# The last attention of a Perceiver-like block: projections with tokens on partitions and head norms along the free axis

## The chip, the cores and the metric

The kernel runs on one core of a Trainium2 chip. The metric is the device time of one execution in microseconds, smaller is better; the profile shows one execution, with the time of every instruction on TensorE, VectorE, ScalarE and GpSimd, and the loads that SyncE issues.

## The reference

Six sublayers are applied one after the other to `x`, 8 samples of 64 tokens of 512 channels (512 tokens): a linear cross attention, an attention and a mixture of experts, then a cross attention, a sliding-window attention (named `d_` in the kernel), and a last block with an attention (`e_`) and a mixture of experts (`m1`). The change touches the attention of the last block:

```
h = rmsnorm(hidden, attn_norm_w)
q = (h @ q_w.T).reshape(B, S, 16, 128)          # B = 8, S = 64
k = (h @ k_w.T).reshape(B, S, 4, 128)
v = (h @ v_w.T).reshape(B, S, 4, 128)
q = apply_rope(rmsnorm(q, q_norm_w))            # norm over the 128 of a head
k = apply_rope(rmsnorm(k, k_norm_w))
...
# rope: x1, x2 = halves of a head
concatenate([x1 * cos - x2 * sin, x2 * cos + x1 * sin], axis=-1)
...
attn = softmax(causal(q @ k.T / sqrt(128))) @ v
hidden = hidden + attn @ o_w.T
```

All is in float32.

## The kernel before

One program, written by hand: each engine has its list of instructions, and they wait for each other on named semaphores. The order of the work is the order of the code of each engine; `wait_ge(S("name"), n)` holds all that is behind it on that engine. The large work area `ARENA` is cut into tiles by offset, and its parts are used again by later sublayers. `PS` is the PSUM with 8 banks of 512 values per partition.

The last attention runs so:

1. *Norm and transposes.* ScalarE sums the squares of a token's row (`rms_rows`, L1044), VectorE scales the rows into `HN6` (L1529). TensorE transposes `HN6` (`rms_turn`, L2070) into banks 0 to 3, ScalarE copies the blocks out with the norm's weights (L1053) into `XNT`, channels on partitions and 512 tokens along the free axis. TensorE waits for all of it (`n_xnT`).
2. *Projections* (`project("e_")`). 20 tiles `m`, 16 for queries and 4 for keys. Each has one head's 128 columns on partitions and the 512 tokens along the free axis: four products with 128x128 weights from `WQ5` or `WK5` (L1990), into bank `m % 4`. ScalarE (`evac`) copies the tile to `QT5` or `KT5` (L994) and squares it into `SQ6` (L998). The norm goes over the partitions here, so TensorE multiplies the squares with a matrix of ones (`squares`, L2018), which leaves the same sum on every partition. ScalarE takes the root (`std6`, L1009) into `RS6`, VectorE the reciprocal of the 128x512 tile (L1537), and scales the tile with it and the norm's weight (L1538).
3. *Rotation.* VectorE multiplies the swapped halves with the sines (L1543, two products of 64 partitions), GpSimd the tile with the cosines (L671) and adds the two (L673, semaphore `e_rope`). `RS6`, `RA6` and `RB6` have two buffers each, so VectorE's rotation of tile `m` waits for GpSimd's sum of `m - 2`.
4. *Values.* Four tiles with tokens on partitions (L2005), copied to `V5`.
5. *Core* (`core("e_", 16, ...)`), once `e_rope` counts 20: scores (L2038), the mask on VectorE, exponential on ScalarE, a scale on GpSimd (L661), transposes (L2028), product with the values (L2047). Then the output projection (L1590), the norm and the mixture of experts.

The sliding-window attention before it uses the same `project` and `evac` with other norms. On SP, the queue of loads, the weights of this attention (`eq`, `ek`, `ev`, `eo`) are loaded while the attention before runs, then `m1gate`, then the first experts' weights (L390), each behind a semaphore.

Of the kernel before, what the change touches and what calls it, by code (L numbers as in the profile page):

```python
# [58 lines left out]
def build(nc, D, out):  # L59
# [12 lines left out]
    with ctx:  # L72
# [32 lines left out]
        hw6, qw6, kw6, fw6 = VEC[:, 52:56], VEC[:, 56:57], VEC[:, 57:58], VEC[:, 58:62]  # L105
# [66 lines left out]
        qws = tiny(16)  # L172
        nm5, l5, rl5 = tiny(4, 4), tiny(4, 4), tiny(4, 4)
# [133 lines left out]
        RS6 = area(23552, 2, 512)  # L307
        RA6 = area(24576, 2, 512)
        RB6 = area(25600, 2, 512)
        NQ = 15  # L310
# [43 lines left out]
        def _(sp):  # L354
# [132 lines left out]
            load(WQ5, "eq", "ld_q")  # L487
            sp.wait_ge(S("proj_k"), 4)
# [7 lines left out]

            expert_weights("m1", 0)
# [14 lines left out]
        def _(pool):  # L512
# [153 lines left out]
            for m in range(20):  # L666
                v = (QT5[:, m, :] if m < 16 else KT5[:, m - 16, :]).rearrange("p (b n) -> p b n", b=B)
                ra = RA6[:, m % 2, :].rearrange("p (b n) -> p b n", b=B)
                rb = RB6[:, m % 2, :].rearrange("p (b n) -> p b n", b=B)
# [10 lines left out]
        def _(act):  # L680
# [306 lines left out]
            def evac(p, lo, hi):  # L987
                for m in range(lo, hi):
                    dst = QT5[:, m, :] if m < 16 else KT5[:, m - 16, :]
                    if m < 16:  # L990
                        act.wait_ge(S("proj_q"), 16 * SECOND[p] + m + 1)
                    else:
                        act.wait_ge(S("proj_k"), 4 * SECOND[p] + m - 15)
                    ins = A(dst, PS[:, m % 4, :], ACT.Copy)  # L994
                    if p == "e_":
                        if m >= 2:
                            act.wait_ge(S("sq_sum"), 2 + m - 1)
                        ins = A(SQ6[:, m % 2, :], PS[:, m % 4, :], ACT.Square)  # L998
                    ins.then_inc(S("proj_out"), 1)
                    if p == "d_" and m == 17:  # L1000
                        all_root(0)
                    if p == "e_" and m >= 1:
                        std6(m - 1)

            def std6(m):
                act.wait_ge(S("sq_sum"), 2 + m + 1)
                if m >= 2:
                    act.wait_ge(S("e_n"), m - 1)
                A(RS6[:, m % 2, :], PS[:, 4 + m % 2, :], ACT.Sqrt, bias=eps6, scale=1.0 / 128).then_inc(S("sq_root"), 1)  # L1009

            def values(p):
                for t in range(TT):
                    if p == "d_" and t == 2:
                        all_root(1)
                    act.wait_ge(S("proj_v"), TT * SECOND[p] + t + 1)
                    A(V5[:, t, :], PS[:, t, :], ACT.Copy).then_inc(S("values_out"), 1)

            evac("d_", 0, 20)
            values("d_")
# [29 lines left out]
            def rms_turn(p, w):  # L1049
                for t in range(TT):  # L1050
                    act.wait_ge(S("n_xt"), before[p] * TT + t + 1)
                    for k in range(KC):
                        ins = A(XNT[:, k, t * P:(t + 1) * P], PS[:, t, k * P:(k + 1) * P], ACT.Copy,  # L1053
# [4 lines left out]
            rms_turn("en", hw6)  # L1058
            evac("e_", 0, 20)
            std6(19)  # L1060
            values("e_")
            core("e_", 16, PB5, PT6)
            rms_rows("fn", XN)
            rms_turn("fn", fw6)
# [6 lines left out]
        def _(dve):  # L1071
# [460 lines left out]
            link(V.tensor_scalar(qws[:, 0:1], qw6, 1.0 / 128 ** 0.5, None, ALU.mult))  # L1532
            for m in range(20):
                v = QT5[:, m, :] if m < 16 else KT5[:, m - 16, :]
# [5 lines left out]
                if m >= 2:  # L1540
                    dve.wait_ge(S("e_rope"), m - 1)
# [688 lines left out]
```

## Time and profile before

| what | us |
|---|---|
| median of 3 runs (2 others: 3055.79, 3062.01) | 3057.39 |
| the profiled execution's own time | 3059.82 |
| its span, first to last instruction | 3058.0 |
| TensorE busy | 2759.7 (90%) |
| VectorE busy | 1313.4 (43%) |
| ScalarE busy | 1101.4 (36%) |
| GpSimd busy | 821.0 (27%) |

The stages of the last block in the trace, by the start and end of TensorE's instructions: norm transposes from 2604.66, projections from 2610.11, core from 2751.91, output projection from 2792.99, next norm's transposes from 2852.08, experts from about 2889, end at 3058.0.

In the rows below PE is TensorE, PEld its loading of weights, DVE is VectorE, ACT ScalarE, POOL GpSimd and SPq the queue of loads. `L1537` is a line of the kernel, "out<-in" names the tiles, "xN" is the number of instructions. A float32 product of 512 columns stands in the trace as two records. What stands in brackets is the idle time before, and who ended it. A group gives: busy us, mean ns of one | idle before it <- who ended it.

### The profile page before, as it was taken

Reading aid. Unit: us, or ns where it says so; the run is one execution under the profiler, and the core shown is the slowest. Engines: PE = TensorE matmul, PEld = TensorE weight load, DVE = VectorE, ACT = ScalarE, POOL = GpSimd, SP = SyncE. Lnnn points to the kernel's source line nnn. Section 1 sums busy time; section 2 is a strip of 40 time slices with the busy share of each in tenths; the row PEclk is TensorE's granted clock in tenths of the full one; section 3 lists DMA queues with packets and bytes.
Section 4 is the critical chain, followed back from the end, with each engine's and each line's share of the span. In section 5 each row is a group of like instructions: output and inputs, shape, how many; then the busy total and the mean of one; then the engine's idle time right before and its main releaser. Section 6 shows DMA issues by size and latency. Waiting matters only on the chain.

```text
span 3058.0 us, 38430 instructions
## 1 busy us (share of the span) xinstructions
PE 2759.7 (90%) x13180; PEld 2000.1 (65%) x13180; DVE 1313.4 (43%) x2566; ACT 1101.4 (36%) x2441; POOL 821.0 (27%) x610
## 2 busy tenths in 40 slices
PE   8999999987579999969799999999998999869677
PEld 5888888874357777738577777777775454325455
DVE  3333333346433333334255446445545262794233
ACT  4555555522111111131254454455434172324111
POOL 3444444410100000044413422341340531342101
PEclk9999999977699999979799999999999999989798
DMA  4222222232413444242111011101103200110422
GB/s 180 90 89 89 89 89 89 90 138 84 172 48 150 166 165 166 107 150 97 60 46 42 28 36 43 38 18 50 36 14 144 104 15 1 55 75 9 162 83 93
DMA packets 62432, 259.73 MB, mean 85 GB/s; under 512 B 7136, under 2 KB 15328, under 8 KB 56688
## 3 DMA queue, kind: packets, MB, share of 16 engines
q1 hardware_dynamic: 59760, 249.83, 22.0%
q0 software_dynamic: 2560, 8.39, 0.8%
q8 instruction: 72, 1.18, 0.2%
q14 instruction: 40, 0.33, 0.0%
HBM read 236.68 MB, written 29.38 MB: 87 GB/s over the span
## 4 chain that ended last, share of the span: by engine, by line
PE 59%; issue 22%; DVE 9%; POOL 7%; ACT 2%; DMA 1%; POOLq 0%; SPq 0%; ACTq 0%; DVEq 0%
PE PS L1634 9%; PE PS L1574 8%; PE PS L1575 8%; PE PS L1576 8%; PE PS L1590 5%; PE PS L1651 5%; POOL ARENA L621 2%; PE PS L1990 2%; DVE ARENA L1537 2%; POOL split L133 2%; POOL ARENA L623 2%; DVE ARENA L1543 2%; PE PS L2047 1%; PE PS L2038 1%; PE PS L1690 1%
## 5 line engine op out<-in xcount | busy, mean ns | idle before, releaser
L1574 PE MATMUL PS<-split 128*128 128x512 f32 (+5 forms) x1716 | 677.3, 395 | 26.6 <-POOL split L133 23.6
L1575 PE MATMUL PS<-split 128*128 128x512 f32 (+5 forms) x1716 | 660.7, 385 | 0.0
L1576 PE MATMUL PS<-split 128*128 128x512 f32 (+5 forms) x1716 | 660.2, 385 | 0.0
L133 POOL TENSOR_TENSOR split<-ARENA,split 128x512 fp32r<-128x512 f32 (+3 forms) x242 | 406.2, 1680 | 910.0 <-ACT split L888 501.4
L1634 PEld LDWEIGHTS PS<-ARENA 128*128 128x128 f32 x1680 | 316.2, 191 | 172.5 <-issue 141.0
L1634 PE MATMUL PS<-ARENA 128*128 x1680 | 395.8, 379 | 35.2 <-DVE ARENA L1166 17.6
L1574 PEld LDWEIGHTS PS<-split 128*128 128x128 f32 (+3 forms) x1716 | 321.2, 187 | 118.9 <-issue 36.6
L1575 PEld LDWEIGHTS PS<-split 128*128 128x128 f32 (+3 forms) x1716 | 321.2, 187 | 69.8 <-issue 6.1
L1576 PEld LDWEIGHTS PS<-split 128*128 128x128 f32 (+3 forms) x1716 | 321.1, 187 | 68.0 <-issue 0.9
L710 ACT ACTIVATE XNT<-PS 128x128 f32<-128x128 f32 (+1 forms) x210 | 57.9, 276 | 560.6 <-PE PS L1634 560.6
L1651 PE MATMUL PS<-ARENA,XNT 128*128 (+1 forms) x420 | 214.9, 594 | 0.0
L1238 DVE SCALAR_TENSOR_TENSOR PS<-PS,ARENA 128x512 f32<-128x512 f32 (+1 forms) x104 | 72.7, 699 | 296.8 <-ACT ARENA L774 296.8
L548 POOL DMA_INDIRECT ARENA<-result_m,SM x16 | 16.3, 1019 | 644.2 <-DMA result_m<-XNT 640.0
L1427 DVE RECIPROCAL XNT<-XNT 128x512 f32<-128x512 f32 (+1 forms) x24 | 70.8, 2949 | 202.6 <-ACT XNT L950 202.6
L1192 DVE TENSOR_TENSOR ARENA<-PS,ARENA 128x512 f32<-128x512 f32 x108 | 74.7, 692 | 191.8 <-PE PS L1651 191.8
L1590 PE MATMUL PS<-ARENA 128*128 128x512 f32 x320 | 140.3, 600 | 8.2 <-DVE ARENA L1266 5.6
L1990 PE MATMUL PS<-XNT,ARENA 128*128 128x512 f32 x320 | 141.9, 596 | 2.5 <-ACT XNT L1053 1.8
L772 ACT ACTIVATE ARENA<-PS 128x512 f32<-128x512 f32 (+1 forms) x104 | 62.2, 598 | 206.9 <-PE PS L1576 206.9
L894 ACT ACTIVATE ARENA<-PS,VEC 128x512 f32<-128x512 f32 (+1 forms) x96 | 60.8, 633 | 189.3 <-PE PS L1576 189.3
L1590 PEld LDWEIGHTS PS<-ARENA 128*128 128x128 f32 x320 | 61.3, 193 | 86.7 <-issue 79.2
L944 ACT ACTIVATE ARENA<-PS 128x512 f32<-128x512 f32 (+1 forms) x88 | 52.4, 595 | 181.8 <-PE PS L1576 181.8
L1990 PEld LDWEIGHTS PS<-XNT,ARENA 128*128 128x128 f32 x320 | 61.1, 192 | 79.9 <-issue 76.7
(288 smaller groups left out, 4061.9 us busy)
## 6 DMA issues: line engine op xcount, KB each, us to landing
ARENA<-in_m0w SPq DMA_DIRECT2D x88, 768.0 KB, 9.7
ARENA<-in_ctx SPq DMA_DIRECT2D x104, 512.0 KB, 3.5
ARENA<-in_m1w SPq DMA_DIRECT2D x24, 768.0 KB, 9.1
ARENA<-in_ctx SPq DMA_DIRECT2D x16, 1024.0 KB, 4.9
sorted_m<-in_zeros SPq DMA_DIRECT2D x2, 3840.0 KB, 24.6
ARENA<-in_ctx SPq DMA_DIRECT2D x8, 640.0 KB, 3.9
ARENA<-sorted_m SPq DMA_DIRECT2D x18, 256.0 KB, 4.2
result_m<-ARENA SPq DMA_DIRECT2D x18, 256.0 KB, 2.0
```

The costliest lines, as they stand in the source:

```text
L133: return eng.tensor_tensor(dst, src, hi.bitcast(F32), ALU.subtract)
L772: A(KM[0:n, s, :], PS[0:n, bank, :], ACT.Relu, scale=-1.0).then_inc(S("unit_activated"), 1)
L1192: ins = V.tensor_tensor(SUMS[p][q], PS[:, i % 2, :], SUMS[p][q], ALU.add)
L1238: V.scalar_tensor_tensor(ps, ps, 0.0, KM[0:n, s, :], ALU.max, ALU.add).then_inc(S("unit_ready"), 1)
L1427: link(V.reciprocal(RS4[:, lo:lo + w], RS4[:, lo:lo + w]))
L1574: M(out, a[0], b[0], start=start, stop=False)
L1575: M(out, a[0], b[1], start=False, stop=False)
L1576: return M(out, a[1], b[0], start=False, stop=stop)
L1590: ins = M(PS[:, bank + t, :], lhs[:, k, t * P:(t + 1) * P], rhs[:, k, :], start=(k == 0), stop=(k == nk - 1))
L1634: ins = M(PS[:, 4 + i % 2, 0:2 * m], XTQ[p][q][:, k, :], WB[p][f][:, 2 * P * k:][:, bass.ds(at, 2 * m)], start=(k == 0), stop=(k == KC - 1))
L1651: M(PS[:, i % 2, :], HIDT[0:m, i % 2, :], WB[p][f][0:m, 1024:][:, bass.ds(at, C)], start=True, stop=True).then_inc(S("unit_used"), 1)
L1990: ins = M(PS[:, m % 4, :], W[:, k, c * P:(c + 1) * P], XNT[:, k, :], start=(k == 0), stop=(k == KC - 1))
```

## The change

Queries and keys are projected like the values, tokens on partitions. There are 24 chunks, for each of four token tiles the keys, four groups of four query heads, and the values (`CHUNKS`; the 20 without values are `QK6`). A chunk is 128 tokens by 512 columns: four products with 128x128 blocks of `XNT` as the weights and 512 columns of `WK5`, `WQ5` or `WV5` moving. ScalarE squares the chunk out of PSUM, VectorE sums over the 128 of each head (128x4), ScalarE takes the root of the four values (`r6`), VectorE the reciprocal, and VectorE scales out of PSUM into `QN6`. The norm's weights lie along the free axis now and are folded into the tables: a new input `qkw` (128x256) is loaded to `W6`, and six small products on VectorE make `COS6` and `SIN6`, with 1/sqrt(128) in those of the queries. The rotation is two products of 4x64 columns on all partitions on VectorE, and product and sum on GpSimd, into `RA6`. TensorE then transposes the four heads of a chunk (`turn`, banks 6 and 7), and ScalarE copies them to `QT5` or `KT5` (`turned`), as the core wants them. The products with ones are gone. The norm's transposes go to banks 4 to 7, and TensorE waits for one token tile's `XNT` at a time. The load of the first experts' weights also waits for the last rotated chunk. `project`, `evac` and `values` serve the attention before alone, unchanged for it.

```diff
@@ SP
             load(WQ5, "eq", "ld_q")
+            load(W6, "qkw", "ld_q")
...
             load(GATE1, "m1gate", "ld_gate")
+            sp.wait_ge(S("e_rope"), 20)
             expert_weights("m1", 0)
@@ GpSimd
-            for m in range(20):
-                v = (QT5[:, m, :] if m < 16 else KT5[:, m - 16, :]).rearrange("p (b n) -> p b n", b=B)
...
-                pool.wait_ge(S("e_n"), m + 1)
-                chain(pool.tensor_tensor(ra, v, cos6.unsqueeze(1).to_broadcast([P, B, SEQ]), ALU.mult))
-                pool.wait_ge(S("e_rb"), m + 1)
-                pool.tensor_tensor(v, ra, rb, ALU.add).then_inc(S("e_rope"), 1)
+            for n, (t, c) in enumerate(QK6):
...
+                cos = COS6[:, c // 4, :].unsqueeze(1).to_broadcast([P, 4, P])
+                if n >= 2:
+                    pool.wait_ge(S("e_qt"), n - 1)
+                pool.wait_ge(S("e_n"), n + 1)
+                chain(pool.tensor_tensor(ra, v, cos, ALU.mult))
+                pool.wait_ge(S("e_rb"), n + 1)
+                pool.tensor_tensor(ra, ra, rb, ALU.add).then_inc(S("e_rope"), 1)
@@ ScalarE
+            def rows6():
+                def turned(n):
...
+                    act.wait_ge(S("e_qt"), n + 1)
+                    A(dst, PS[:, 6 + n % 2, :].rearrange("p (h n) -> p h n", h=4), ACT.Copy).then_inc(S("e_qts"), 1)
+                n = 0
+                for u, (t, c) in enumerate(CHUNKS):
+                    if c == 5:
+                        act.wait_ge(S("proj_v"), TT + t + 1)
+                        A(V5[:, t, :], PS[:, u % 4, :], ACT.Copy).then_inc(S("values_out"), 1)
+                        continue
+                    act.wait_ge(S("proj_q"), 16 + n + 1)
+                    if n >= 2:
+                        act.wait_ge(S("sq_sum"), 2 + n - 1)
+                    A(SQ6[:, n % 2, :], PS[:, u % 4, :], ACT.Square).then_inc(S("proj_out"), 1)
+                    if n >= 3:
+                        turned(n - 3)
+                    act.wait_ge(S("sq_sum"), 2 + n + 1)
+                    A(r6[:, n % 2, :], ms6[:, n % 2, :], ACT.Sqrt, bias=eps6, scale=1.0 / 128).then_inc(S("sq_root"), 1)
+                    n += 1
+                for m in range(n - 3, n):
+                    turned(m)
@@ VectorE
-            for m in range(20):
...
-                link(V.reciprocal(RS6[:, m % 2, :], RS6[:, m % 2, :]))
-                V.scalar_tensor_tensor(v, v, w, RS6[:, m % 2, :], ALU.mult, ALU.mult).then_inc(S("e_n"), 1)
...
+            def scaled(n):
...
+                dve.wait_ge(S("sq_root"), 2 + n + 1)
+                link(V.reciprocal(r6[:, n % 2, :], r6[:, n % 2, :]))
+                if n >= 2:
+                    dve.wait_ge(S("e_rope"), n - 1)
+                V.tensor_tensor(v, src, r6[:, n % 2, :].unsqueeze(2).to_broadcast([P, 4, P]), ALU.mult).then_inc(S("e_n"), 1)
+                dve.wait_ge(S("e_n"), n + 1)
                 for lo, hi in ((0, 64), (64, 0)):
...
+                    ins = V.tensor_tensor(rb[:, :, lo:lo + 64], v[:, :, hi:hi + 64],
+                                          SIN6[:, c // 4, lo:lo + 64].unsqueeze(1).to_broadcast([P, 4, 64]), ALU.mult)
                 ins.then_inc(S("e_rb"), 1)
+            for n in range(len(QK6)):
+                dve.wait_ge(S("proj_out"), 20 + n + 1)
+                V.tensor_reduce(ms6[:, n % 2, :], SQ6[:, n % 2, :].rearrange("p (h n) -> p h n", h=4), AX.X,
+                                ALU.add).then_inc(S("sq_sum"), 1)
+                if n >= 1:
+                    scaled(n - 1)
+            scaled(len(QK6) - 1)
@@ TensorE
-            def squares(m):
...
-                M(PS[:, 4 + m % 2, :], ones, SQ6[:, m % 2, :], start=True, stop=True).then_inc(S("sq_sum"), 1)
...
+                def turn(n):
+                    pe.wait_ge(S("e_rope"), n + 1)
...
+                for u, (t, c) in enumerate(CHUNKS):
+                    if c == 4:
+                        pe.wait_ge(S("n_xnT"), before["en"] * TT + t + 1)
+                    if u >= 4:
+                        t0, c0 = CHUNKS[u - 4]
+                        if c0 == 5:
+                            pe.wait_ge(S("values_out"), TT + t0 + 1)
+                        else:
+                            pe.wait_ge(S("e_n"), QK6.index((t0, c0)) + 1)
+                    w = (WK5 if c == 4 else WV5) if c >= 4 else WQ5[:, :, 512 * c:512 * c + 512]
+                    for k in range(KC):
+                        ins = M(PS[:, u % 4, :], XNT[:, k, t * P:(t + 1) * P], w[:, k, :], start=(k == 0), stop=(k == KC - 1))
+                    ins.then_inc(S("proj_v" if c == 5 else "proj_q"), 1)
+                    if c < 5:
+                        n += 1
+                        if n >= 3:
+                            turn(n - 3)
+                turn(len(QK6) - 2)
+                turn(len(QK6) - 1)
...
             pe.wait_ge(S("values_out"), 2 * TT)
-            pe.wait_ge(S("e_rope"), 20)
+            pe.wait_ge(S("e_qts"), 20)
```

TensorE's instructions at the start of the stage, before: the output projection of the attention before, the norm's transposes, two projections, and from there on a product with ones behind each.

```order
L1590 MATMUL PS<-ARENA 128x512 x64
L2070 MATMUL PS<-CONST,ARENA 128x128 x16
L1990 MATMUL PS<-XNT,ARENA 128x512 x8
L2018 MATMUL PS<-ARENA,CONST 128x512
L1990 MATMUL PS<-XNT,ARENA 128x512 x4
```

The same place after the change: three chunks one after the other, then a turn behind each query or key chunk.

```order
L1625 MATMUL PS<-ARENA 128x512 x64
L2095 MATMUL PS<-CONST,ARENA 128x128 x16
L2125 MATMUL PS<-ARENA,XNT 128x512 x12
L2107 MATMUL PS<-CONST,ARENA 128x128 x4
L2125 MATMUL PS<-ARENA,XNT 128x512 x4
```

The products with ones (L2018) went, the turns (L2107) came, one place later in the row.

TensorE at the end of the stage, before: the last key tile, the values, and the scores (L2038) as the first of the core.

```order
L1990 MATMUL PS<-XNT,ARENA 128x512 x4
L2018 MATMUL PS<-ARENA,CONST 128x512
L2005 MATMUL PS<-ARENA,XNT 128x512 x4
L2018 MATMUL PS<-ARENA,CONST 128x512
L2005 MATMUL PS<-ARENA,XNT 128x512 x12
L2038 MATMUL PS<-ARENA 128x128 x16
```

And after: the last query chunks, the last value chunk behind a turn, and the two last turns just ahead of the scores (L2063).

```order
L2125 MATMUL PS<-ARENA,XNT 128x512 x4
L2107 MATMUL PS<-CONST,ARENA 128x128 x4
L2125 MATMUL PS<-ARENA,XNT 128x512 x4
L2107 MATMUL PS<-CONST,ARENA 128x128 x8
L2063 MATMUL PS<-ARENA 128x128 x16
L2053 MATMUL PS<-CONST,XNT 128x128 x4
```

The value chunks now stand among the others, and between the last of them and the scores there are two turns that wait for GpSimd.

VectorE at the start of the stage, before: the normed rows, then reciprocal, scale and rotation of one tile after the other.

```order
L1527 RECIPROCAL SM<-SM 128x4
L1529 TENSOR_SCALAR ARENA<-XN,SM 128x512 x4
L1532 TENSOR_SCALAR SM<-VEC 128x1
L1537 RECIPROCAL ARENA<-ARENA 128x512
L1538 SCALAR_TENSOR_TENSOR ARENA<-ARENA,SM 128x512
L1543 TENSOR_TENSOR ARENA<-ARENA,CONST 64x512 x2
```

And after: six table products, two reduces, and then per chunk reciprocal, scale, rotation and the reduce of the chunk after the next.

```order
L1548 RECIPROCAL SM<-SM 128x4
L1550 TENSOR_SCALAR ARENA<-XN,SM 128x512 x4
L1556 SCALAR_TENSOR_TENSOR ARENA<-ARENA,CONST 128x128
L1557 SCALAR_TENSOR_TENSOR ARENA<-ARENA,CONST 128x64
L1558 SCALAR_TENSOR_TENSOR ARENA<-ARENA,CONST 128x64
L1556 SCALAR_TENSOR_TENSOR ARENA<-ARENA,CONST 128x128
L1557 SCALAR_TENSOR_TENSOR ARENA<-ARENA,CONST 128x64
L1558 SCALAR_TENSOR_TENSOR ARENA<-ARENA,CONST 128x64
L1578 TENSOR_REDUCE SM<-ARENA 128x4 x2
L1566 RECIPROCAL SM<-SM 128x4
L1569 TENSOR_TENSOR ARENA<-PS,SM 128x512
L1572 TENSOR_TENSOR ARENA<-ARENA 128x4x64 x2
L1578 TENSOR_REDUCE SM<-ARENA 128x4
```

The reciprocal moved from 128x512 to 128x4, the scale takes its tile from PSUM, and the reduce of a later chunk stands ahead of each scale.

## Rows read from the trace of the kernel before

**Rows 1.** The first line of the page.

```profile
span 3058.0 us, 38430 instructions
```

**Rows 2.** The chain of waits, its start, second period and end (start, us, what).

```profile
2619.04 3.37 DVE ARENA L1537
2622.43 0.76 DVE ARENA L1538
...
2625.61 3.36 DVE ARENA L1537
...
2750.51 1.27 POOL ARENA L673
```

**Rows 3.** Groups of instructions from 2600 to 2752, shapes apart (columns as on the page).

```profile
L1537 DVE RECIPROCAL ARENA<-ARENA 128x512 f32<-128x512 f32 x20 | 67.0, 3352 | 13.8 <-ACT ARENA L1009 13.2
L1543 DVE TENSOR_TENSOR ARENA<-ARENA,CONST 64x512 f32<-64x512 f32 x40 | 47.0, 1174 | 1.0
L671 POOL TENSOR_TENSOR ARENA<-ARENA,CONST 128x512 f32<-128x512 f32 x20 | 35.4, 1771 | 137.3 <-DVE ARENA L1538 137.3
...
L673 POOL TENSOR_TENSOR ARENA<-ARENA 128x512 f32<-128x512 f32 x20 | 25.3, 1265 | 13.8 <-DVE ARENA L1543 13.8
...
L998 ACT ACTIVATE ARENA<-PS 128x512 f32<-128x512 f32 x20 | 11.9, 597 | 0.0
...
L1031 ACT ACT_TABLE_LOAD x1 | 1.3, 1283 | 0.0
```

**Rows 4.** Two stretches: length; busy PE, PEld, DVE, ACT, POOL; clock, DMA share, GB/s.

```profile
2619.00:2654.00 35.00, 35.00 (x83) 15.36 (x82) 34.38 (x21) 11.17 (x20) 15.20 (x10) 1.00 0.00 0
2654.00:2737.00 83.00, 62.24 (x131) 24.77 (x129) 81.53 (x52) 21.05 (x39) 38.21 (x25) 0.96 0.00 0
```

**Rows 5.** TensorE in order of time (start, us, line, operation).

```profile
2604.66 3.65 PE L2070 MATMUL PS<-CONST,ARENA 128*128 128x128 f32 x16 [5.57 <-DVE ARENA L1529]
2610.11 7.13 PE L1990 MATMUL PS<-XNT,ARENA 128*128 128x512 f32 x16 [1.80 <-ACT XNT L1053]
...
2617.94 3.60 PE L1990 MATMUL PS<-XNT,ARENA 128*128 128x512 f32 x8
2621.37 1.02 PE L2018 MATMUL PS<-ARENA,CONST 128*128 128x512 f32 x2
2622.23 3.60 PE L1990 MATMUL PS<-XNT,ARENA 128*128 128x512 f32 x8
...
2751.91 5.24 PE L2038 MATMUL PS<-ARENA 128*128 128x128 f32 x32 [15.26 <-POOL ARENA L673]
...
2762.56 0.60 PE L2028 MATMUL PS<-CONST,XNT 128*128 128x128 f32 x4
2762.99 1.02 PE L2047 MATMUL PS<-ARENA 128*128 128x512 f32 x2
```

**Rows 6.** The rotation's half products, L1543: shortest, median, longest, in ns.

```profile
L1543 DVE TENSOR_TENSOR ARENA<-ARENA,CONST x40: 685/1172/1670, 2623.2 to 2748.7; 64x512 f32<-64x512 f32 x40
```

**Rows 7.** Groups of the whole span on VectorE and GpSimd, shapes apart.

```profile
L1502 DVE TENSOR_REDUCE SM<-XNT 128x4 f32<-128x512 f32 x48 | 32.9, 685 | 0.1
...
L1497 DVE TENSOR_TENSOR XNT<-PS,CONST 128x512 f32<-128x512 f32 x16 | 11.0, 690 | 7.4 <-PE PS L2038 7.4
...
L1485 DVE RECIPROCAL SM<-SM 128x4 f32<-128x4 f32 x48 | 8.1, 169 | 2.7 <-ACT XNT L1031 2.7
...
L1111 DVE TENSOR_TENSOR ARENA<-SM 128x256 f32<-128x256 f32 x2 | 0.9, 426 | 0.1
...
L661 POOL TENSOR_TENSOR XNT<-XNT,SM 128x512 f32<-128x512 f32 x48 | 50.0, 1042 | 87.5 <-DVE SM L1485 87.5
```

**Rows 8.** SP, the queue of loads, in order of time.

```profile
2737.05 4.11 SPq L390 DMA_DIRECT2D ARENA<-in_m1w  x8
```

**Rows 9.** Two stretches around 2608 us, columns as in Rows 4.

```profile
2606.00:2608.00 2.00, 2.00 (x11) 1.93 (x10) 0.00 (x0) 2.00 (x9) 0.00 (x0) 0.50 1.10 475
2608.00:2610.00 2.00, 0.31 (x2) 0.00 (x0) 0.00 (x0) 2.00 (x8) 0.00 (x0) 0.96 0.80 344
```

More of the change, by code:

```diff
@@ L306, in build @@
         SQ6 = area(22528, 2, 512)
-        RS6 = area(23552, 2, 512)
+        QN6 = area(23552, 2, 512)
         RA6 = area(24576, 2, 512)
         RB6 = area(25600, 2, 512)
+        W6 = area(35392, 2, P)
+        COS6, SIN6 = area(35648, 2, P), area(35904, 2, P)
+        CHUNKS = [(t, c) for t in range(TT) for c in (4, 0, 1, 2, 3, 5)]
+        QK6 = [x for x in CHUNKS if x[1] < 5]
         NQ = 15
@@ L999, in evac @@
-                    ins.then_inc(S("proj_out"), 1)
-                    if p == "d_" and m == 17:
-                        all_root(0)
[L1002 to L1011, printed above, removed]
+                        act.wait_ge(S("proj_k"), m - 15)
@@ L1012, in values @@
+            def values():
                 for t in range(TT):
-                    if p == "d_" and t == 2:
+                    if t == 2:
                         all_root(1)
-                    act.wait_ge(S("proj_v"), TT * SECOND[p] + t + 1)
+                    act.wait_ge(S("proj_v"), t + 1)
                     A(V5[:, t, :], PS[:, t, :], ACT.Copy).then_inc(S("values_out"), 1)
-            evac("d_", 0, 20)
-            values("d_")
+            evac(0, 20)
+            values()
             def core(p, n, PB, PT):
@@ L1992, in project @@
                     ins.then_inc(S("proj_" + name), 1)
[L1993 removed]
+                    if m == 17:
                         all_squares(0)
[L1995 to L1997 removed]
+                pe.wait_ge(S("ld_v"), 16)
                 for t in range(TT):
[L1999 to L2002 removed]
+                    pe.wait_ge(S("proj_out"), 17 + t)
+                    if t == 2:
                         all_squares(1)
@@ L2063, in _, with rms_turn @@
             to_rows("d_", OT5, WO5, 16)
-            def rms_turn(p):
+            def rms_turn(p, bank):
                 for t in range(TT):
@@ L2069, in rms_turn, with rows6 @@
                     for k in range(KC):
-                        ins = nc.tensor.transpose(PS[:, t, k * P:(k + 1) * P], HN6[:, t, k * P:(k + 1) * P], ident)
+                        ins = nc.tensor.transpose(PS[:, bank + t, k * P:(k + 1) * P], HN6[:, t, k * P:(k + 1) * P], ident)
                     ins.then_inc(S("n_xt"), 1)
-                pe.wait_ge(S("n_xnT"), before[p] * TT + TT)
-            rms_turn("en")
-            project("e_")
+            def rows6():
+                def turn(n):
+                    pe.wait_ge(S("e_rope"), n + 1)
+                    if n >= 2:
+                        pe.wait_ge(S("e_qts"), n - 1)
+                    else:
+                        pe.wait_ge(S("n_xnT"), before["en"] * TT + TT)
+                    for h in range(4):
+                        ins = nc.tensor.transpose(PS[:, 6 + n % 2, h * P:(h + 1) * P], RA6[:, n % 2, h * P:(h + 1) * P], ident)
+                    ins.then_inc(S("e_qt"), 1)
+                n = 0
+                pe.wait_ge(S("ld_q"), 48)
+                pe.wait_ge(S("ld_k"), 32)
+                pe.wait_ge(S("ld_v"), 32)
+                for u, (t, c) in enumerate(CHUNKS):
[5 more added lines that the diff above has]
+                            pe.wait_ge(S("values_out"), TT + t0 + 1)
+                        else:
+                            pe.wait_ge(S("e_n"), QK6.index((t0, c0)) + 1)
[9 more added lines that the diff above has]
+                turn(len(QK6) - 1)
+            rms_turn("en", 4)
+            rows6()
             def score6(i, h):
@@ L2091, in _ @@
             to_rows("e_", OT5, WO5, 16)
-            rms_turn("fn")
+            rms_turn("fn", 0)
+            pe.wait_ge(S("n_xnT"), before["fn"] * TT + TT)
             pe.wait_ge(S("ld_gate"), 32)
```

83 lines of the change are left out of this document (34 added, 49 removed).

## The prediction

> **What bounds the stage now.** I read the chain of waits first, then the groups of instructions in the stage, then the busy times of the engines in a stretch of it, and last the order in time around its start and its end. The profiled execution spans 3058.0 us [rows 1].
>
> The chain of waits through the last attention's projections is one engine. From 2619.04 us to 2750.51, where GpSimd's last sum starts, it names VectorE alone, and it repeats: a reciprocal of 3.37 us, a scale by the norm weight of 0.76 us, the rotation, and the next reciprocal 6.57 us after the one before (2625.61 - 2619.04) [rows 2]. Twenty such periods are 131.4 us. The reader is to see that the reciprocal is of a full 128x512 tile: 20 of them cost 67.0 us at 3352 ns each, half of the period, although a tile holds only one different value per head and token; the squares' sums had been spread over all partitions by a product with a matrix of ones. The two half-height products of the rotation are 40 at 1174 ns [rows 3]. In the stretch 2654 to 2737 VectorE is busy for 81.53 of 83 us, TensorE for 62.24 [rows 4]: TensorE waits. The attention's core starts at 2751.91, when GpSimd has added the last rotated tile (2750.51) [rows 2, 5].
>
> **The change, part by part.**
>
> *Off VectorE:* the 20 wide reciprocals, the 20 scales from SBUF, the 40 half-height products. *Off TensorE:* the 20 products with ones (two records each, 0.86 us per pair, 2622.23 - 2621.37 [rows 5]). *Off ScalarE:* one of its three passes of 512 elements per tile becomes the copy of the transposed tile, the wide root becomes one of four values.
>
> *VectorE per chunk now* (20 query and key chunks; the four value chunks need none). Sum of squares per head: a reduce of 128x512 to 128x4, 685 ns (L1502). Reciprocal of four values: 169 ns (L1485). Scale out of PSUM: a product of 128x512 with one operand in PSUM, 690 ns (L1497) [rows 7]. Rotation: two products of 128x256, 426 ns each (L1111), if nothing is in their way [rows 7]. That is 2.4 us. Something is in their way: of today's 40 half products the shortest took 685 ns and the longest 1670 ns [rows 6], and GpSimd's product beside them 1771 ns, against 1042 ns for its product of the same size in the softmax (L661) [rows 3, 7]. The times fit engines that take turns. GpSimd and the first half start on the same signal; the half runs 0.69 us, GpSimd waits about 0.65 of that and then needs 1771 - 650 = 1.12 us; the second half's 1670 ns are that 1.12 and 0.55 of its own. I take the turns as given: first half 0.43, GpSimd 1.12, second half 0.4, so the pair takes 1.95 us and GpSimd's product 1.5. VectorE's chunk is then 0.69 + 0.17 + 0.69 + 1.95 and about 0.1 between them = 3.6 us. The bounds are 2.4 (no turns) and 5.1 us (both halves at the longest row, 1670 ns).
>
> The Trainium skill, page "SBUF — State Buffer", section "Who interferes with whom", states this as a rule: a VectorE instruction with two SBUF inputs and a GpSimd instruction that reads SBUF exclude each other, the second blocks until the first ends, and a reduce or an instruction with one SBUF input does not take part. The trace agrees for the products (685 and 1670 ns). By the rule only the two products of a chunk meet GpSimd's first; without it a chunk would cost 2.5 us and the end of the stage below would come 1.4 us earlier.
>
> *GpSimd per chunk:* 1.5 for the product, 0.5 for the second half, 1.27 for the sum (L673) [rows 3] = 3.3 us.
>
> *ScalarE per chunk:* one square (597 ns, L998 [rows 3]), one copy of the same size and a small root: under 2 us.
>
> *TensorE.* A projection of 128x512 over four contractions is 8 records in 3.43 us (2621.37 - 2617.94) [rows 5]. All 24 chunks keep that: same moving width, same 128x128 weights, only the operands change sides. 24 x 3.43 = 82.3. A turn of four transposes takes 0.43 us (2762.99 - 2762.56) [rows 5]. Eighteen of the 20 lie ahead of the last projection's end: 7.7. Together 90.1 us. Between two query or key chunks TensorE has 3.86 us of work, and per token tile 5 x 3.86 + 3.43 = 22.7 us, so VectorE or GpSimd would only become the bound from 22.7 / 5 = 4.5 us per chunk. VectorE's 3.6 and GpSimd's 3.3 lie below it. **TensorE becomes the bound.**
>
> *Do the new waits hold TensorE up?* Call E the end of chunk n's projection. The square ends at E + 0.9 (its 0.6, and 0.3 for the hand-over: records end 3.60 - 3.43 = 0.17 behind their cadence, the rest is my allowance); VectorE reduces, and scales chunk n only behind the reduce of n+1 (the order in the code), which ends at E + 3.86 + 1.6; the scaled tile stands at E + 6.4. That frees the PSUM bank, which chunk n+4 wants at E + 12: 5 us spare. Rotation 1.95 and sum 1.27 end at E + 9.7; its turn is queued behind chunk n+3, E + 11.6: 1.9 us spare. This is the tighter wait. Behind it in the queue stands everything of TensorE. It holds while VectorE and GpSimd need less than 1.9 us more than I count.
>
> *The start* moves forward. Today TensorE ends its 16 transposes at 2608.3 and waits until 2610.11 for all four token tiles (2604.66 + 3.65) [rows 5]. The key chunk of the first token tile wants the first four transposes only, long copied by then, and banks 4 to 7 keep the others apart: start 2608.3, 1.8 us earlier. The six table products (128x128 and smaller) lie on VectorE before the first square is there: nothing.
>
> *The end.* Last value chunk ends at 2608.3 + 90.1 = 2698.4; the last query chunk ended 3.86 us before, at Z = 2694.5. From there: square Z + 0.9; reduce Z + 1.6; scale of chunk 18 at Z + 2.5, its rotation until Z + 4.5, its sum until Z + 5.9; scale of chunk 19 at Z + 5.4, its first product waits for that sum, Z + 6.3, GpSimd Z + 7.4, second Z + 7.9, sum Z + 9.2; transposes 0.66, copy 0.6 and hand-overs: the core starts at Z + 10.6 = 2705.1. Today 2751.91. **The difference is 46.8 us.** The ends of this tail by the rows: without turns 1.4 less, with both halves at 1670 ns 3 more.
>
> *The moved loads.* The first expert weights now wait for the last rotated tile instead of the last value projection, since the tables lie in their place. Today they are issued at 2737.05, over 4.11 us [rows 8], 15 us before the core; then about as it starts. Queued behind them on SP are the weights that wait for the output projection, and the sorted rows. Their first use is behind the core and the output projection, over 100 us later: nothing. If that cover were gone, 13 us of lateness would show in full. The one added load (128 KB) stands a whole attention ahead. ScalarE's load of the exponential's table (1283 ns [rows 3]), hidden today, now follows the last copy, while the first exponential waits behind the first scores and two passes of VectorE of 0.69 us each: nothing.
>
> *Everything behind* keeps its instructions and their order, and is taken to move as a block.
>
> **The sum.** 3058.0 - 46.8 = 3011.2 us of span; the profiled execution took 3059.82, so 3013.0 for such a one. The median of the runs shown is 3057.39, 2.4 lower: 3010.6, which I give as 3010.5.
>
> **Rivals.**
>
> *VectorE and GpSimd stay the bound* (0.13). For it: 3.6 against 4.5 us is near, and the new shapes (four pieces of 64) are in no row. Against it: even a full-height product on GpSimd takes 1.77 us, its wait included [rows 3]. With both products at 1670 ns a chunk takes 5.1 us; 20 x 5.1 = 102 from the first square (2612.7), plus 2.5 for sum, turn and copy: core at 2717, saving 35, 3022.5 us.
>
> *TensorE at its lower clock* (0.03), the case of a slower kernel. The granted clock was 0.50 in 2606 to 2608 [rows 9], which is 1.2 of 2.4 GHz, behind the idle time before the transposes. A projection would take 6.86, a turn 0.87 us: 180 us instead of 90, 43 slower than now, 3100. It decides from about half of the records at that clock. Against it: the clock was 0.96 in 2608 to 2610 [rows 9], before the first projection, and 1.00 in 2619 to 2654 with TensorE busy throughout [rows 4], and the new stage leaves it no gap. The Trainium skill, page "TensorE: Matmul & The Clock Gate", section "Part 4: PE-mode transpose", says that the full clock does not engage for transposes, which speaks against a stage with 72 of them between the projections; the trace differs, since the clock rose right behind 16 transposes with nothing else before it.
>
> *Part of it is given back behind the stage* (0.07): weights that land during the core, or a colder start of a later stage. 5 to 8 us, 3017.
>
> *A little more is gained* (0.05): today the first score products run slow (32 records in 5.24 us after 15.26 us of idle [rows 5]; 32 at 0.108 are 3.5). With gaps of only 2 to 3 us before, the core may begin at full clock, and the turns may cost less: 50 saved, 3007.
>
> *No change that can be told* (0.02): the waits form a ring of 6.3 us or more per chunk.
>
> **How the numbers follow.** The forecast has 0.70, its own range 3006 to 3015 (the tail's bounds, and the 2 us by which runs differ). The range 3004 to 3021 takes in the smaller give-back and the larger gain and part of the first rival. Under 0.2% (6 us) a measurement of this kernel can't tell from no change. Faster 0.95, same 0.02, slower 0.03.
>
> **What the profile would show.** Right: TensorE busy for nearly all of 2608 to 2698 at granted clock 1.00, the chain of waits on the projections with VectorE only in the last 10 us; the reduce at 0.69, the reciprocal at 0.17, the scale at 0.69, the pair of products at about 1.9 us, GpSimd's product at 1.5; first score product near 2705; experts unchanged. Wrong: idle time of TensorE before the transposes with GpSimd as its cause (the 1.9 us spare are gone), or before a projection with VectorE's scale; a product pair over 3 us; a granted clock well below 1 in the stage; a core or an expert stage longer than before.

## The result, and the profile after

| | before | after |
|---|---|---|
| median of 4 runs each, us | 3056.6 | 3031.4 |
| all runs, us | 3055.79, 3055.81, 3057.39, 3062.01 | 3031.12, 3031.22, 3031.59, 3032.36 |
| the profiled execution, its span | 3059.82, 3058.0 | 3031.59, 3030.0 |

The ratio is 0.9914, 95% interval 0.9897 to 0.9932. The kernel is faster by 25.2 us, where about 47 were forecast (from 3057.39 to 3010.5), and 3031.4 lies outside the stated range of 3004 to 3021.

First the stage itself, from the norm's transposes to the first scores. Before it took 2751.91 - 2604.66 = 147.25 us [rows 5]. TensorE in order of time in the changed kernel (start, us, line, operation, idle before and its releaser); L2095 are the norm's transposes, L2125 projections, L2107 turns, L2063 scores:

```profile
2606.97 3.65 PE L2095 MATMUL PS<-CONST,ARENA 128*128 128x128 f32 x16 [5.57 <-DVE ARENA L1550]
2610.43 10.48 PE L2125 MATMUL PS<-ARENA,XNT 128*128 128x512 f32 x24
2622.97 0.66 PE L2107 MATMUL PS<-CONST,ARENA 128*128 128x128 f32 x4 [2.05 <-POOL ARENA L683]
2623.46 5.29 PE L2125 MATMUL PS<-ARENA,XNT 128*128 128x512 f32 x8
2628.59 0.60 PE L2107 MATMUL PS<-CONST,ARENA 128*128 128x128 f32 x4
2629.03 3.60 PE L2125 MATMUL PS<-ARENA,XNT 128*128 128x512 f32 x8
2634.25 0.66 PE L2107 MATMUL PS<-CONST,ARENA 128*128 128x128 f32 x4 [1.62 <-POOL ARENA L683]
2634.74 7.03 PE L2125 MATMUL PS<-ARENA,XNT 128*128 128x512 f32 x16
...
2719.37 0.66 PE L2107 MATMUL PS<-CONST,ARENA 128*128 128x128 f32 x4 [1.62 <-POOL ARENA L683]
2722.46 0.66 PE L2107 MATMUL PS<-CONST,ARENA 128*128 128x128 f32 x4 [2.43 <-POOL ARENA L683]
2723.89 6.68 PE L2063 MATMUL PS<-ARENA 128*128 128x128 f32 x32 [0.78 <-ACT ARENA L1014]
```

The stage takes 2723.89 - 2606.97 = 116.92 us: 30.3 less than before, 16.5 more than the 100.4 of the prediction (2705.1 - 2604.66). The brackets show where they are. Ten of the 20 turns wait for GpSimd's sum (L683): the first for 2.05 us, eight for 1.62, and the last one, just ahead of the scores, for 2.43. (The tail is what lies between the last query chunk and the scores.) A chunk's records start at 2629.03 and the turn behind them at 2634.25, 1.79 us behind the 3.43 that a chunk takes. A turn that waited is followed by one that does not wait; where a value chunk stands between, by two of them. The 8 records at 2623.46, behind the first wait, need 5.29 us instead of 3.60; the granted clock is 0.59 in 2623.40 to 2627.40.

Then the groups of the stage (busy us, mean ns of one | idle before, releaser):

```profile
L1572 DVE TENSOR_TENSOR ARENA<-ARENA 128x256 f32<-128x256 f32 x40 | 37.0, 966 | 0.7
...
L681 POOL TENSOR_TENSOR ARENA<-ARENA 128x512 f32<-128x512 f32 x20 | 28.9, 1446 | 117.5 <-DVE ARENA L1569 112.3 <-PE PS L2107 5.2
L683 POOL TENSOR_TENSOR ARENA<-ARENA 128x512 f32<-128x512 f32 x20 | 25.3, 1263 | 8.5 <-DVE ARENA L1572 8.5
L1569 DVE TENSOR_TENSOR ARENA<-PS,SM 128x512 f32<-128x512 f32 x20 | 13.8, 692 | 0.7
L1578 DVE TENSOR_REDUCE SM<-ARENA 128x4 f32<-128x512 f32 x20 | 13.7, 686 | 44.2 <-ACT ARENA L1025 44.1
...
L1566 DVE RECIPROCAL SM<-SM 128x4 f32<-128x4 f32 x20 | 3.4, 168 | 0.0
```

The durations came close to the counted ones: the wide reciprocal of 3352 ns [rows 3] is 168 ns, reduce and scale are 686 and 692, GpSimd's product 1446 (I said 1.5 us), the pair of half products 2 x 966 ns (I said 1.95). TensorE is busy in all of the stage but its waits, at granted clock 1.00 in the long stretch, and VectorE is no longer near full (41.91 of 65 us). Columns as in [rows 4]:

```profile
2654.00:2719.00 65.00, 55.66 (x163) 25.36 (x161) 41.91 (x64) 18.88 (x40) 34.48 (x26) 1.00 0.00 1
2723.90:2725.90 2.00, 2.00 (x9) 2.00 (x10) 0.00 (x0) 1.15 (x1) 0.00 (x0) 0.50 0.96 353
2725.90:2727.90 2.00, 2.00 (x12) 2.00 (x11) 1.59 (x3) 0.47 (x3) 0.00 (x0) 0.50 1.02 421
```

The last two rows are the start of the core, and come back below. Behind the first scores the kernel is as it was: 3030.0 - 2723.89 = 306.11 us to the end, before 3058.0 - 2751.91 = 306.09. The core alone takes 41.5 us for 41.1, and the time is made up behind it; in the profiles of all the kernels below, 305.0 to 307.4 us lie behind the start of the scores. The first experts' weights, which now wait for the last rotation, cost nothing there. The SP queue:

```profile
2722.43 4.14 SPq L395 DMA_DIRECT2D ARENA<-in_m1w  x8
```

### The profile page after: what moved, and what is told of

Same layout as the page of the kernel before. It is cut to its first block, busy times and chain, and to the rows that moved or that the text cites. A ratio compares the mean times of both kernels' runs of the same rounds, so it can differ in the third digit from the quotient of the medians.

```text
span 3030.0 us, 38558 instructions
## 1 busy us (share of the span) xinstructions
PE 2751.1 (91%) x13220; PEld 2000.4 (66%) x13220; DVE 1252.5 (41%) x2591; ACT 1096.4 (36%) x2441; POOL 814.3 (27%) x610
## 4 chain that ended last, share of the span: by engine, by line
PE 62%; issue 22%; POOL 8%; DVE 5%; ACT 2%; DMA 1%; POOLq 0%; SPq 0%; ACTq 0%; DVEq 0%
PE PS L1669 10%; PE PS L1609 9%; PE PS L1610 8%; PE PS L1611 8%; PE PS L1625 5%; PE PS L1686 5%; POOL ARENA L628 2%; PE PS L2025 2%; POOL split L133 2%; PE PS L2125 2%; POOL ARENA L630 2%; PE PS L2063 2%; PE PS L2072 1%; PE PS L1725 1%; PE PS L1712 1%
## 5 line engine op out<-in xcount | busy, mean ns | idle before, releaser
L1951 PE MATMUL PS<-ARENA 128*64 128x128 f32 (+1 forms) x1664 | 106.4, 289 | 0.0
L1934 PE MATMUL PS<-CONST,ARENA 128*128 128x128 f32 (+1 forms) x832 | 99.2, 275 | 5.0 <-DVE XN L1439 4.9
```

What stands on the lines that cost most here:

```text
L1934: ins = nc.tensor.transpose(PS[0:w, TBANK[g], n * P:(n + 1) * P], PB4[:, 2 * (p % 2) + f // CT, lo:lo + w], ident)
L1951: ins = M(PS[64 * d:64 * d + 64, 7, 0:P], V4[0:w, t, P * p + 64 * d:P * p + 64 * d + 64], PT4[0:w, CT * d + t, :], start=(t == 0), stop=(t ...
```

## The experiments

The experiments were measured in two groups, the first four and the last four, each with its own runs of the kernel before. "Stage" is always the time from the norm's transposes to the first scores, in the profiled execution.

**The kernel before once more.**

> The kernel before, unchanged. The profiled execution of before took 3059.82 us, while three of its four shown runs lie between 3055.8 and 3057.4; the changed kernel's trace is 2.4 us later than before's from 18 us on, already in the start. If the start is only spread between executions, this run's ratio to before is 1.000 and its profile is off from the first by a few us, in one or two places and nowhere in the last attention. If the changed program pays something at its start, this profile starts like the first one of before, within 0.3 us at its first copies out of PSUM.

Median 3062.4 us of 10 runs (3053.25 to 3069.43); ratio to before 1.0009, interval 0.9995 to 1.0023. VectorE's first instruction that waits for a product of TensorE, in the first profile of before, in this one, and in the changed kernel:

```profile
18.36 0.69 DVE L1214 TENSOR_SCALAR ARENA<-PS 128x512 f32<-128x512 f32 x1 [5.72 <-PE PS L1677]
```

```profile
21.14 0.69 DVE L1214 TENSOR_SCALAR ARENA<-PS 128x512 f32<-128x512 f32 x1 [8.45 <-PE PS L1677]
```

```profile
20.83 0.69 DVE L1235 TENSOR_SCALAR ARENA<-PS 128x512 f32<-128x512 f32 x1 [8.30 <-PE PS L1712]
```

The unchanged kernel can start 2.8 us later than in its first profile, just as the changed one did, and its stage takes 147.28 us again (147.25 in the first profile). Between executions the time varies by several us ahead of the stage: in the profiles here the norm's transposes start anywhere from 2596.92 to 2607.62. This spread can account for the 25.2 us of the medians against the 30.3 of the stage. The interval (21 to 31 us) holds both, and the 4 runs of before in the table lie on the low side of the spread: the two groups of experiments have medians of 3060.28 (13 runs) and 3058.97 (7 runs) for the same kernel, and this run 3062.4. The stage is compared by itself below.

**Each turn one chunk later.**

```diff
                         n += 1
-                        if n >= 3:
-                            turn(n - 3)
+                        if n >= 4:
+                            turn(n - 4)
+                turn(len(QK6) - 3)
                 turn(len(QK6) - 2)
```

> The changed kernel with each turn (four transposes) one query or key chunk later in TensorE's queue: behind chunk n+3, as my prediction had counted, where the changed kernel has it behind n+2. Theory A (place in the queue): rotation and sum of chunk n end 9.3 us behind its projection, the turn stands at 7.9 us and holds all of TensorE; one place later it stands at 11.6 and waits no more. The waits of 1.62 us ahead of the turns (17.4 us in all) are gone but for the last two turns, the core starts 16 to 17 us after less, time about 3015. Theory B (two buffers of the rotated chunk): GpSimd's product of chunk n waits for the turn of n-2, so a later turn delays GpSimd more: slower than 3031.4, by up to one turn and wait each, 3035 or more. Theory C (VectorE and GpSimd take turns and set the pace between them): no change, 3031.

3010.96 us (4 runs, 3005.59 to 3018.46), ratio 0.984 (0.9815 to 0.9865). TensorE in order of time:

```profile
2607.62 3.67 PE L2095 MATMUL PS<-CONST,ARENA 128*128 128x128 f32 x16 [5.57 <-DVE ARENA L1550]
2611.08 13.99 PE L2125 MATMUL PS<-ARENA,XNT 128*128 128x512 f32 x32
...
2701.04 0.60 PE L2107 MATMUL PS<-CONST,ARENA 128*128 128x128 f32 x4
2702.82 0.66 PE L2107 MATMUL PS<-CONST,ARENA 128*128 128x128 f32 x4 [1.18 <-POOL ARENA L683]
2705.92 0.66 PE L2107 MATMUL PS<-CONST,ARENA 128*128 128x128 f32 x4 [2.43 <-POOL ARENA L683]
2707.35 5.19 PE L2063 MATMUL PS<-ARENA 128*128 128x128 f32 x32 [0.78 <-ACT ARENA L1014]
```

No turn waits before the tail; 3.6 us of waits for the sum are left of 17.4. The stage takes 2707.35 - 2607.62 = 99.7 us; the prediction's working gives 100.4. Theory B (two buffers) and C (the pace of VectorE and GpSimd) foresaw no gain here, and fall: nothing was made faster or given another buffer.

**VectorE scales a chunk directly behind its own reduce.**

```diff
                                 ALU.add).then_inc(S("sq_sum"), 1)
-                if n >= 1:
-                    scaled(n - 1)
-            scaled(len(QK6) - 1)
+                scaled(n)
```

> The changed kernel with VectorE's order turned: chunk n is scaled and rotated directly behind its own reduce, not behind the reduce of n+1; turns stay where they are. VectorE then waits for ScalarE's root in each chunk (about 0.6 us). Theory A: the rotated chunk is ready about 6.3 us behind its projection instead of 9.3, ahead of the turn's place at 7.9 us: waits gone, about 3015, a little less for a shorter end. Theory B: the same gain only if the turn of n-2 is over by then; it is, so B would also give a gain here. Theory C: VectorE's chunk grows from 3.6 to 4.1 us and GpSimd's stays, so 3031 or slower.

3012.5 us, ratio 0.9853 (0.9836 to 0.987), stage 97.55 us. TensorE's order is that of the changed kernel, turns behind chunk n+2:

```profile
2605.80 3.67 PE L2093 MATMUL PS<-CONST,ARENA 128*128 128x128 f32 x16 [5.57 <-DVE ARENA L1550]
...
2699.68 0.60 PE L2105 MATMUL PS<-CONST,ARENA 128*128 128x128 f32 x4
2701.92 0.66 PE L2105 MATMUL PS<-CONST,ARENA 128*128 128x128 f32 x4 [1.64 <-POOL ARENA L683]
2703.35 3.81 PE L2061 MATMUL PS<-ARENA 128*128 128x128 f32 x32 [0.78 <-ACT ARENA L1014]
```

The same waits go from the other side, by having the rotated chunk ready earlier. The tail is shorter as well: 1.64 us of wait for the sum in it, against 1.18 and 2.43 with the later turns. The 32 records of the first scores take 3.81 us here, at full clock:

```profile
2703.40:2705.40 2.00, 2.00 (x18) 2.00 (x19) 0.85 (x2) 1.11 (x1) 0.00 (x0) 1.00 0.95 375
```

**Three buffers for the rotated chunk.**

```diff
-        RA6 = area(24576, 2, 512)
-        RB6 = area(25600, 2, 512)
+        RA6 = area(25600, 3, 512)
+        RB6 = area(24576, 2, 512)
...
-                if n >= 2:
-                    pool.wait_ge(S("e_qt"), n - 1)
+                if n >= 3:
+                    pool.wait_ge(S("e_qt"), n - 2)
```

> The changed kernel with three buffers for the rotated chunk instead of two, so GpSimd's product of chunk n waits for the turn of n-3, and not n-2. Theory A: GpSimd's waits for TensorE (5.2 us in the groups) vanish, but the turn of every second chunk still stands before its sum: 3031, within 2 us. Theory B: the waits go, about 3015. Theory C: 3031.

3029.96 us, ratio 0.9911 (0.9891 to 0.993): as theory A says. TensorE in order of time, then GpSimd's product in the groups:

```profile
2596.92 3.58 PE L2095 MATMUL PS<-CONST,ARENA 128*128 128x128 f32 x16 [5.57 <-DVE ARENA L1550]
...
2637.14 0.66 PE L2107 MATMUL PS<-CONST,ARENA 128*128 128x128 f32 x4 [1.62 <-POOL ARENA L683]
...
2713.47 5.17 PE L2063 MATMUL PS<-ARENA 128*128 128x128 f32 x32 [0.78 <-ACT ARENA L1014]
```

```profile
L681 POOL TENSOR_TENSOR ARENA<-ARENA 128x512 f32<-128x512 f32 x20 | 29.0, 1449 | 117.7 <-DVE ARENA L1569 112.5 <-PE PS L2107 5.2
```

The stage takes 116.55 us, with the same waits but for the last two (1.67 and 2.09 us). My expectation that GpSimd's 5.2 us "for TensorE" would vanish failed, and it shows how to read such a row: the turn named is that of the chunk just before, and the product needs only that of three chunks before (of two before in the changed kernel). The turn merely ends at the moment at which VectorE's scale comes, and the later of the two is named. It was a wait for the scale in both kernels; with the later turns the scale itself is named, for the same 0.74 us before each product.

**Before, without the wide reciprocal.** One part of the change alone: the reciprocal is taken of 4 columns only, so the queries and keys come out wrong, and all other work is done.

```diff
-                link(V.reciprocal(RS6[:, m % 2, :], RS6[:, m % 2, :]))
+                link(V.reciprocal(RS6[:, m % 2, 0:4], RS6[:, m % 2, 0:4]))
```

> The kernel before with one part of the change alone: the reciprocal of the 128x512 roots is left out (it is taken of 4 columns of the tile only, so queries and keys are scaled with the root, not its reciprocal; all else is computed). My reading of before: VectorE's period of 6.57 us is the reciprocal's 3.35 plus 3.2; without it VectorE needs 3.2 us per tile, TensorE 4.29 (projection and product with ones), so TensorE sets the pace. From the norm's transposes to the first scores 5.45 + 20 x 4.29 + 4 x 3.43 + 0.9 = 105.9 us instead of 147.3, the time 41 us below before. If GpSimd and VectorE set the pace by taking turns (their product pair and sum make 1.8 + 0.7 + 1.3 = 3.7 us per tile and more with ScalarE's wide root in the chain), it stays above 115 us.

3017.9 us, ratio 0.9862 (0.9841 to 0.9883). TensorE, then two groups on VectorE:

```profile
2604.67 3.42 PE L2070 MATMUL PS<-CONST,ARENA 128*128 128x128 f32 x16 [5.57 <-DVE ARENA L1529]
2610.11 8.83 PE L1990 MATMUL PS<-XNT,ARENA 128*128 128x512 f32 x16 [2.02 <-ACT XNT L1053]
...
2712.33 3.84 PE L2038 MATMUL PS<-ARENA 128*128 128x128 f32 x32 [0.69 <-ACT ARENA L1016]
```

```profile
L1543 DVE TENSOR_TENSOR ARENA<-ARENA,CONST 64x512 f32<-64x512 f32 x40 | 47.0, 1176 | 1.0
...
L1538 DVE SCALAR_TENSOR_TENSOR ARENA<-ARENA,SM 128x512 f32<-128x512 f32 x16 | 20.7, 1297 | 0.6
```

The stage takes 107.66 us against 105.9 expected; the first 16 records at 8.83 us for 7.13 [rows 5] are the difference, with the granted clock at 0.50 in 2612 to 2614. TensorE no longer waits inside the stage, so the reciprocal in VectorE's period was what held it, and taking it away is worth more than the whole change gave: without it the stage in the old order is 9 us shorter than in the changed kernel. (The kernel can't do without it: this is the price, not a version.) The scale from SBUF (L1538) takes 1297 ns here in the mean of the queries' 16, 751 before: GpSimd's sum now runs beside it.

**A short product on GpSimd.** It takes one column per head, so the queries and keys come out wrong; all other work is done.

```diff
-                chain(pool.tensor_tensor(ra, v, cos, ALU.mult))
+                chain(pool.tensor_tensor(ra[:, :, 0:1], v[:, :, 0:1], cos[:, :, 0:1], ALU.mult))
```

> The changed kernel with GpSimd's product with the cosines taken of one column per head only (the rest of the rotated chunk is left as it lies, so queries and keys are not what the reference has; all other work is done). VectorE's second product then hardly waits for GpSimd: the pair takes 0.85 to 0.95 us instead of 1.83, and the rotated chunk is ready 0.9 to 1.0 us earlier. If the waits ahead of the turns are latency against their place in the queue (theory A), each of the waits of 1.79 us gets shorter by just that, to 0.8 or 0.9, and the stage from the norm's transposes to the first scores takes 116.9 - 9 x 0.95 - 2 x 0.95 = about 106.5 us. If the pace were set by GpSimd's busy time, the stage would shrink by 20 x 1.1 to below TensorE's 95.

One run, 3011.05 us. TensorE, then the two products:

```profile
2600.06 3.54 PE L2095 MATMUL PS<-CONST,ARENA 128*128 128x128 f32 x16 [5.57 <-DVE ARENA L1550]
...
2623.40 0.66 PE L2107 MATMUL PS<-CONST,ARENA 128*128 128x128 f32 x4 [0.55 <-POOL ARENA L683]
...
2704.50 3.81 PE L2063 MATMUL PS<-ARENA 128*128 128x128 f32 x32 [0.78 <-ACT ARENA L1014]
```

```profile
L1572 DVE TENSOR_TENSOR ARENA<-ARENA 128x256 f32<-128x256 f32 x40 | 15.6, 432 | 0.7
...
L681 POOL TENSOR_TENSOR ARENA<-ARENA 128x4 f32<-128x4 f32 x20 | 7.7, 383 | 126.4 <-DVE ARENA L1569 126.4
```

Stage 104.44 us (106.5 expected; most of the rest is that the records behind the first wait, now 0.98 us, no longer run slow). The half products take 432 ns each beside a short product of GpSimd and 966 beside a full one. The pair ends 1.07 us sooner (2 x 966 - 2 x 432), and the waits ahead of the turns go from 1.62 to 0.55, by the same 1.07. The wait is the age of the rotated chunk against the place of its turn, us for us. (The one run can't give an interval; the reading rests on its trace.)

**The values behind all queries and keys**, three of the last turns among them, on top of the later turns.

```diff
-        CHUNKS = [(t, c) for t in range(TT) for c in (4, 0, 1, 2, 3, 5)]
+        CHUNKS = [(t, c) for t in range(TT) for c in (4, 0, 1, 2, 3)] + [(t, 5) for t in range(TT)]
...
                         if n >= 4:
                             turn(n - 4)
+                    elif t < 3:
+                        turn(17 + t)
```

> The changed kernel with the turns one place later (as in the run of that name) and the four value chunks all behind the 20 query and key chunks, with the last three turns among them. No wait is left inside (VectorE's 3.6 us against TensorE's 3.87), and the tail of 10 us, in which TensorE waited for VectorE and GpSimd, lies beside three value chunks. From the norm's transposes to the first scores: 3.5 + 24 x 3.43 + 20 x 0.435 + 1.1 = 95.6 us, 4 below that run, about 3007; the score products start at full clock, 1.4 us more. If the ring of VectorE and GpSimd is in truth slower than 3.87 us per chunk and only the value chunks between gave it time, waits ahead of turns come back and the stage takes 99 or more.

3008.0 us, ratio 0.983 (0.9809 to 0.985):

```profile
2604.34 3.40 PE L2094 MATMUL PS<-CONST,ARENA 128*128 128x128 f32 x16 [5.56 <-DVE ARENA L1549]
...
2699.62 3.84 PE L2062 MATMUL PS<-ARENA 128*128 128x128 f32 x32 [0.69 <-ACT ARENA L1020]
```

Stage 95.28 us for 95.6 expected, no wait of TensorE inside but 0.69 us ahead of the scores. 20 chunks run through with no value chunk between, so VectorE and GpSimd do keep up with 3.87 us. It has the shortest stage and the lowest median of the versions that compute the right result: 0.983 of before, against 0.9914 for the changed kernel. Its interval overlaps those of the two kernels with one place moved, so among these three only the stage tells them apart.

**The same, with VectorE's order turned too.**

> The same with VectorE's order turned as well (each chunk scaled directly behind its own reduce). VectorE's chunk grows to 4.1 us, since it waits for ScalarE's root, against TensorE's 3.87 with no value chunk between: VectorE falls behind by 0.2 us per chunk, 4 us in all, against 3.8 us of slack at the turns. Stage 95.6 to 98 us, same as or up to 2 us slower than the run with values last alone.

3009.0 us, ratio 0.9832 (0.9815 to 0.985), stage 95.6 us: no difference that can be told from the one above. With the tail covered, it doesn't matter when a chunk is scaled, as long as its turn doesn't wait.

## Why the prediction was wrong

*What bounds before:* right. With the wide reciprocal gone the stage falls by 39.6 us and TensorE no longer waits inside it.

*The prices of the new instructions, the turns of VectorE and GpSimd on SBUF, the share of each engine per chunk:* right, to about 0.2 us per chunk: from the rows VectorE's four steps take 3.5 us (3.6 with gaps, I said) and GpSimd's 3.1 (3.3). Taking the pair at 1.95 us and not at 0.85 was right: it measured 1.93, and 0.86 with GpSimd's product gone. The rule of the Trainium skill for it (page "SBUF — State Buffer", section "Who interferes with whom") held, also for what takes no part: the reduce, 686 ns in the mean, took 0.69 us at 2633.29, beside GpSimd's sum.

*TensorE's work, 3.43 us per chunk and 0.43 per turn:* right. The kernel with the turns later does 24 chunks and 17 turns in one piece, from 2611.08 to the turn at 2701.04: 90.0 us, where these prices give 89.6.

*"Its turn is queued behind chunk n+3, E + 11.6: 1.9 us spare":* this is the step that failed. (E is the end of chunk n's projection.) The turn stands behind chunk n+2. `n` is raised ahead of `turn(n - 3)` in TensorE's loop, while in ScalarE's loop `turned(n - 3)` stands before `n += 1`: the place that I counted is that of ScalarE's copy. The listed order showed it, too: three chunks, then a turn. And the prediction's own sum of TensorE's work has it: "Eighteen of the 20" turns ahead of the last projection's end is right for chunk n+2; behind chunk n+3 there are 17. So the turn's place is two chunks and two turns behind E, E + 7.7; the rotated chunk stands at about E + 9.5 (3.87 and 5.4 make 9.3 by the rows below, 9.7 as I counted), and instead of 1.9 us spare there is a lack of 1.8. One such wait, read back from the turn at 2634.25. ScalarE, VectorE and GpSimd in order of time, one after the other:

```profile
2628.79 0.60 ACT L1025 ACTIVATE ARENA<-PS 128x512 f32<-128x512 f32 x1 [6.19 <-PE PS L2125]
...
2629.42 0.69 DVE L1578 TENSOR_REDUCE SM<-ARENA 128x4 f32<-128x512 f32 x1 [4.47 <-ACT ARENA L1025]
2630.03 0.17 DVE L1566 RECIPROCAL SM<-SM 128x4 f32<-128x4 f32 x1
2630.23 0.69 DVE L1569 TENSOR_TENSOR ARENA<-PS,SM 128x512 f32<-128x512 f32 x1
2630.95 1.83 DVE L1572 TENSOR_TENSOR ARENA<-ARENA 128x256 f32<-128x256 f32 x2
...
2631.06 1.44 POOL L681 TENSOR_TENSOR ARENA<-ARENA 128x512 f32<-128x512 f32 x1 [4.71 <-DVE ARENA L1569]
2632.93 1.27 POOL L683 TENSOR_TENSOR ARENA<-ARENA 128x512 f32<-128x512 f32 x1 [0.42 <-DVE ARENA L1572]
```

The turn of chunk 2 waits for the sum that starts at 2632.93; that for the scale of chunk 2 (2630.23); that stands behind the reduce of chunk 3 (2629.42), whose square starts at 2628.79, when chunk 3 has ended. From there 5.4 us lie to the end of the sum, and TensorE has one chunk and one turn, 3.87 us, to fill them with. While a turn waits, VectorE goes on with the next chunk, whose gate (the projection behind it) was over before the wait; so the next turn finds it ready, and the one after is again 1.8 us short: two chunks per 9.6 us. A value chunk between gives the same respite once more. I had even named this wait as the tight one, what stands behind it, and idle time before the transposes as the sign of being wrong; the place in the queue was the number that I had not counted off.

The sum of it: idle time before the turns is 13.8 us more than in the kernel with later turns (17.4 - 3.6), each wait costs 0.17 us more than its idle time (1.79 for 1.62), 1.4 for the eight that went, and the slow records at 2623.46 cost 1.7: 16.9 of the 17.2 us between the two stages.

*The start, 1.8 us earlier:* right; 3.46 us from the first transpose to the first projection, before 5.45, so 2.0.

*The tail of 10.6 us:* right in size; in the changed kernel the last query chunk's records start at 2710.28 and end 3.43 later, 10.2 us before the scores.

*The moved loads and all behind the stage:* right, 306.1 us both.

*The rivals.* The one on VectorE and GpSimd as the bound lies nearest to the measured time (3022.5 for 3031.4, still 9 short), for a wrong reason: the two are busy for less than 3.9 us per chunk, and keep up when the turn stands later. The gain at the start of the core that I gave 0.05 did not come in the changed kernel (6.68 us for the first 32 score records, 5.24 before [rows 5]); it came with the shorter tail. The one on the lower clock did not come as named: with a turn of four transposes behind each chunk the clock was 1.00 from 2654 to 2719. Short stretches at the lower clock came behind waits, and cost 1.7 us behind the first turn and 1.4 at the first scores. What the Trainium skill says of transposes (page "TensorE: Matmul & The Clock Gate", section "Part 4: PE-mode transpose") did not show here; as the turns are 0.43 of 3.87 us per chunk, this stretch alone would be a weak test of it. Nothing was given back behind the stage (306.1 us both).

## What to carry to other kernels

A wait stands at a place in a queue. Before counting what is spare, write down from the listed order, not from the loop's index, what stands between the producer's start and the waiting instruction, on every engine that takes part. If the product is late by a part of a chunk, try a move by one place where the buffers allow it, on either side: the wait one place later (17 us of the stage here) or the product one place earlier (19 us). Value chunks used as cover for the tail were worth another 4 us on top of the later turns.

## What the runs showed of the hardware

TensorE's clock at the start of the core differs by what stood ahead of it. In the changed kernel the granted clock is 0.50 (1.2 GHz) in the first 6 us of scores, to 2729.90, behind waits of 1.62, 2.43 and 0.78 us with a turn between each; 32 records took 6.68 us. With the turns later (waits of 1.18, 2.43 and 0.78 us) the clock was 0.50 for the first 2 us and they took 5.19. With one wait of 1.64 us and the same 0.78, the clock stayed 1.00 (2.4 GHz) and they took 3.81. The stage's first wait of 2.05 us was followed by 8 records in 5.29 us instead of 3.60; none of the waits of 1.62 us inside the stage was followed by slow records. At the start of the projections before, 16 records took 7.13 us behind a wait of 1.80 us and, without the wide reciprocal, 8.83 behind one of 2.02.

A VectorE scale with both operands in SBUF (L1538) grew from 751 to 1297 ns in the mean when GpSimd's sum ran beside it. It grows by as much as it meets of the sum: begun 0.47, 0.41, 0.33 and 0.27 us behind a sum's start it took 1.34, 1.41, 1.47 and 1.54 us (from 2655.22 to 2668.10 in that trace). So it is not only plain products that take turns with GpSimd.
